# Early loads, shared TensorE idle time, one loop moved to other engines, and a new hand-over from the keys' stage to the last attention, in an eight-core gated cross-attention and mixture-of-experts kernel

## The chip, the cores and the metric

The kernel runs on the 8 cores of one Trainium2 chip. Each core has five engines with an instruction queue each: TensorE (PE, with its weight loads PEld), VectorE (DVE), ScalarE (ACT), GpSimd (POOL) and SyncE (SP), which here issues all transfers. The queues meet at semaphores. The metric is the device time of the slowest core in microseconds; lower is better. The eight cores do the same work on eight batch entries and never wait for each other.

## The reference

The input `x` is 8 batches x 56 tokens x 256, with a context of 1500 tokens x 256 for each batch. Four layers follow, each a gated cross-attention and a gated mixture of experts:

```python
x = x + jnp.tanh(g_xattn[0]) * _L0_xattn_ref(_layernorm(x), ctx_2048, mask, ...)  # softmax, scores clipped at 50
x = x + jnp.tanh(g_ffn[0]) * _L0_ffn_ref(_layernorm(x), ...)    # 8 experts of width 96, best 2
x = x + jnp.tanh(g_xattn[1]) * _L1_xattn_ref(_layernorm(x), ctx_2048, ctx_2048, ...)  # 4 key groups, a bias linear in the distance
x = x + jnp.tanh(g_ffn[1]) * _L1_ffn_ref(_layernorm(x), ...)    # 32 experts of width 96, best 8
x = x + jnp.tanh(g_xattn[2]) * _L2_xattn_ref(_layernorm(x), ctx_2048, ...)        # linear attention, below
x = x + jnp.tanh(g_ffn[2]) * _L2_ffn_ref(_layernorm(x), ...)    # 8 experts of width 176, best 2, and a shared one
x = x + jnp.tanh(g_xattn[3]) * _L3_xattn_ref(_layernorm(x), ctx_2048, ...)        # 8-bit steps, below
x = x + jnp.tanh(g_ffn[3]) * _L3_ffn_ref(_layernorm(x), ...)    # 16 experts of width 128, best 2, and two shared ones
```

Linear attention (layer 2) has no softmax. The features are `f(a) = where(a > 0, a + 1, exp(a))`, which is `relu(a) + exp(min(a, 0))`; the keys' features are summed against the values over all tokens, once, and by themselves:

```python
q, k = f(query @ Wq.T), f(kv @ Wk.T)
kv_summary = einsum('bhsd,bhse->bhde', k, v); k_sum = k.sum(axis=-2)
out = (q @ kv_summary) / (q . k_sum + 1e-6) * sigmoid(query @ Wg.T + bg) @ Wo.T
```

In layer 3 queries, keys, values and softmax weights are rounded to steps of a scale (`_fq_sym`, `_fq_unsigned`). Queries of every batch see the keys of all batches, 8 x 1500 of them, and the values' scale is a maximum over them all.

## The kernel before

**Stages.** Every core runs x0, f0, x1, f1, x2, f2, keys, x3, f3 (x for attention, f for experts). A stage writes PE's, ACT's, DVE's, POOL's and SP's instructions by hand, in program order of each engine; nothing reorders them. Tokens lie as two halves of 64 (`TP`), one for each half of a pair of experts or heads. The context has 12 tiles of 125 keys (`KP`, `KN`), or thirds of 500 (`KC`). A `Norm` is a layer norm on DVE and ACT with two transposes on PE (L191); PE waits for it at the start of each stage.

**x0.** SP loads the whole context first, then x, constants, `pair_sum`, and x0's key weights `wk` and bias `bk` (L122 to L541). PE waits for `wk`, `bk` and the context, projects keys for head half 0 and then 1 (L571), and values (L576). In the attention loop PE computes scores of a chunk of 125 keys for all 16 heads (`scores`, L585, two PSUM banks), DVE clips them (L685), ACT takes the exponential (L657), PE weighs the values (L594). There are two pairs of banks, so `scores(n)` waits for the clip of chunk n-2. After it PE finishes the denominators (L608), the output projection (L614) and two of three key projections of x1 (L777, L778).

**Ffn.** A loop over pairs of experts: `up` (gate and up matmuls, L323, L328), on ACT the gate's function, on DVE the product, then `turn` (transposes, L336) and `down` (L343). Four banks hold `up` results; `turn` lags `up` by LEAD = 2 pairs and `down` by 3. Weights have a ring of buffers that `Weights.sync` refills when `down` is done.

**x1.** One pass of scores only for row maxima (PE L830, DVE L894), then shifted scores and exponentials (PE L845, L852). The PE waits for the chosen maxima (L835).

**x2.** All 12 tiles in the stage: PE projects keys and values of a tile (L960), ACT does Relu, DVE copies values with a column of ones (L1035), takes min(a, 0) (L1038), ACT Exp, DVE adds (L1030), PE sums features against values and ones (L967). Then the summary is masked, multiplied with the queries' features (L987) and projected (L992).

**keys.** 16 slabs of 750 keys: PE projects (L1236), ACT takes, DVE finds scales and rounds to int16 and casts to bf16, POOL multiplies back to step times scale (`khat`, L1346), PE transposes (L1246), ACT, DVE and POOL split each value in 3 bf16 parts, SP stores them in DRAM as `k_parts` (3, 256, 12000). Behind the loop the two last slabs' transposes come, then the values' scale: transposes (L1274), maximum, a diagonal, one broadcast matmul (L1278), and `row_ready`.

**x3.** 96 chunks (8 head pairs x 12 chunks of 1000 keys). `first` computes scores of a chunk with 3-part keys, 96 rows deep (L1518), for DVE's maxima (L1655); once a head pair's 12 chunks are through, its bias is known, and `second` (the same matmuls) feeds ACT's exponential (L1616), whose steps PE turns (L1541) and weighs (L1552). `first` runs 14 chunks ahead (AHEAD). Keys come back from `k_parts` in slots of two chunks, three transfers a slot.

**keep_busy** emits identity matmuls whose result nobody reads (L75); before, only x3's end and f3 call it.

## Time and profile before

| | us |
|---|---|
| median of 3 runs | 698.29 |
| lowest, highest | 695.77, 699.02 |
| profiled execution | 694.88 |
| its span (slowest core, core 3) | 693.1 |
| spans of all cores | 685.7 to 693.1 |

| engine | busy, share of the span |
|---|---|
| PE | 603.1 us, 87% |
| DVE | 450.6 us, 65% |
| ACT | 389.5 us, 56% |
| POOL | 244.4 us, 35% |

The profile is a record of the profiled execution on its slowest core, so every time below is set against 694.88 us, of which 1.8 us lie around the span. Stretches of the timeline are named by their start in us from the span's start. TensorE's granted clock is 1.00 at 2.4 GHz and 0.50 at 1.2 GHz.

### The profile page before, as it was taken

How to read it: one execution, taken by the hardware profiler on the slowest of the kernel's cores; microseconds unless marked ns; L12 is line 12 of the kernel's file. 1: busy time of each engine (PE TensorE's matmuls, PEld its weight loads, DVE VectorE, ACT ScalarE, POOL GpSimd, SP SyncE). 2: the span in 40 equal slices, each digit the busy share in tenths (PEclk: the TensorE clock that was granted, in tenths of full speed). 3: DMA queues.
4: the chain of work that ended last, by engine and by line, in shares of the span. 5: the costliest groups of instructions: out<-in, count | busy, mean ns of one | idle time of the engine just before them, and what ended most of it. 6: DMA issues, size and time to landing. Idle time of an engine off the chain costs nothing.

```text
span 693.1 us, 11536 instructions; the slowest of 8 cores (685.7 to 693.1 us)
## 1 busy us (share of the span) xinstructions
PE 603.1 (87%) x4213; PEld 316.8 (46%) x4213; DVE 450.6 (65%) x796; ACT 389.5 (56%) x649; POOL 244.4 (35%) x228
## 2 busy tenths in 40 slices
PE   3977887969896989899899999837999999999897
PEld 1555352435485544344344444321455554554443
DVE  1264538032255337988778989868799999998352
ACT  3234330742334365677577777630688888888921
POOL 2000000000000001354544555533688988889500
PEclk9998667769998699999999999955799999999999
DMA  8991040006930212265855657358233333338202
GB/s 236 270 255 28 1 120 16 2 0 169 255 99 0 66 57 89 85 159 137 162 147 145 189 132 173 110 134 225 74 111 113 114 112 113 110 109 264 86 1 96
DMA packets 52310, 82.52 MB, mean 119 GB/s; under 512 B 7368, under 2 KB 39084, under 8 KB 52254
## 3 DMA queue, kind: packets, MB, share of 16 engines
q1 hardware_dynamic: 52254, 81.78, 44.1%
q8 instruction: 34, 0.56, 0.3%
q14 instruction: 22, 0.18, 0.1%
HBM read 63.27 MB, written 18.49 MB: 118 GB/s over the span
## 4 chain that ended last, share of the span: by engine, by line
PE 60%; DVE 21%; DMA 8%; ACT 5%; issue 3%; POOL 1%; SPq 1%; ACTq 0%; DVEq 0%; POOLq 0%
PE banks L1518 12%; PE banks L1236 11%; PE banks L1541 7%; DVE k_whole L1370 4%; PE banks L323 3%; DVE k_scale L1365 3%; PE banks L960 3%; PE banks L343 3%; PE banks L1552 3%; DMA k_ctx<-in_all_ctxT 2%; DMA w_down<-in_f_w_down 2%; DVE x_largest L894 2%; PE banks L571 2%; PE banks L576 2%; DMA k_parts<-k_part 2%
## 5 line engine op out<-in xcount | busy, mean ns | idle before, releaser
L1236 PE MATMUL banks<-k_wkv,k_ctx 128*125 128x512 f32 x384 | 172.6, 598 | 4.1 <-DMA k_ctx<-in_all_ctxT 2.8
L1616 ACT ACTIVATE x_steps<-banks,x_bias,q_pair_scale 128x1000 uint16<-128x1000 f32 x96 | 113.6, 1183 | 44.0 <-PE banks L1518 41.4
L1655 DVE TENSOR_REDUCE x_largest<-banks 128x1 f32<-128x500 f32 x192 | 121.6, 672 | 11.1 <-PE banks L1518 11.0
L1518 PE MATMUL banks<-x_kS,q_qS 96*128 96x500 bf16 x384 | 121.9, 401 | 6.4 <-DMA x_kS<-k_parts 3.0
L1346 POOL TENSOR_TENSOR k_k<-k_scale,k_whole 125x1536 f32<-125x1536 f32 x16 | 44.9, 2808 | 230.5 <-DVE k_whole L1371 230.5
L1236 PEld LDWEIGHTS banks<-k_wkv,k_ctx 128*125 128x125 f32 x384 | 70.0, 189 | 83.4 <-issue 76.5
L1641 POOL TENSOR_TENSOR x_v_steps<-values,k_row 125x256 f32<-125x256 f32 x96 | 68.7, 725 | 31.9 <-DVE values L1678 31.9
L1646 POOL TENSOR_SCALAR values<-x_v_steps 125x256 bf16<-125x256 f32 x72 | 76.9, 1068 | 6.3
L1343 POOL TENSOR_TENSOR k_part<-k_rest,k_part 128x750 bf16<-128x750 f32 x32 | 49.9, 1562 | 64.0 <-ACT k_part L1305 51.8
L1541 PE MATMUL banks<-ident,x_steps 128*128 128x128 bf16 x768 | 59.4, 221 | 7.0 <-ACT x_r8T L1626 2.4
L1294 ACT ACTIVATE k_k<-banks 125x512 f32<-125x512 f32 x48 | 28.7, 597 | 54.9 <-PE banks L1236 54.9
L1541 PEld LDWEIGHTS banks<-ident,x_steps 128*128 128x128 bf16 x768 | 47.8, 98 | 21.4 <-issue 15.1
L1287 ACT ACTIVATE banks<-k_bkv 125x1024 f32<-125x1024 f32 x48 | 49.5, 1033 | 3.5 <-PE banks L1225 2.9
L1518 PEld LDWEIGHTS banks<-x_kS,q_qS 96*128 96x128 bf16 x384 | 32.4, 99 | 39.9 <-DVE x_largest L1655 9.2
L1667 DVE CAST x_r8T<-banks 125x896 bf16<-125x896 uint16 x64 | 39.6, 619 | 14.7 <-PE banks L1541 14.4
L1357 DVE TENSOR_REDUCE k_row<-values 125x256 f32<-125x1536 f32 x16 | 45.5, 2846 | 0.0
L1246 PE MATMUL banks<-ident,k_k 125*128 125x125 f32 x192 | 28.2, 286 | 15.8 <-DVE k_rest L1376 15.8
L1365 DVE TENSOR_REDUCE k_scale<-k_k 125x96 f32<-125x1536 f32 x16 | 28.1, 1753 | 19.7 <-ACT values L1295 19.6
L323 PE MATMUL banks<-w_in,xnT 128*64 128x192 f32 (+2 forms) x288 | 38.2, 407 | 3.0 <-DMA w_down<-in_f_w_down 3.0
L403 DVE SCALAR_TENSOR_TENSOR h<-banks,w_pair,act_g 128x96 f32<-128x96 f32 (+2 forms) x39 | 12.2, 322 | 41.4 <-ACT act_g L381 41.3
L1246 PEld LDWEIGHTS banks<-ident,k_k 125*128 125x128 f32 x192 | 22.9, 148 | 35.6 <-issue 35.3
L387 ACT ACTIVATE hT<-banks 96x128 f32<-96x128 f32 (+2 forms) x39 | 10.7, 274 | 48.4 <-PE banks L336 48.4
(277 smaller groups left out, 839.7 us busy)
## 6 DMA issues: line engine op xcount, KB each, us to landing
k_parts<-k_part SPq DMA_DIRECT2D x48, 375.0 KB, 5.0
x_kS<-k_parts SPq DMA_DIRECT2D x144, 125.0 KB, 2.5
k_ctx<-in_all_ctxT SPq DMA_DIRECT2D x16, 750.0 KB, 6.5
w_in<-in_f_w_in SPq DMA_DIRECT2D x20, 384.0 KB
w_down<-in_f_w_down SPq DMA_DIRECT2D x20, 192.0 KB
w_in<-in_f_w_in SPq DMA_DIRECT2D x10, 352.0 KB
w_in<-in_f_w_in SPq DMA_DIRECT2D x6, 512.0 KB
w_down<-in_f_w_down SPq DMA_DIRECT2D x10, 176.0 KB
```

The lines of the kernel that those rows point to most:

```text
L323: last = nc.tensor.matmul(self.up_ps[i % self.UP_RING][t * TP:(t + 1) * TP], P.xnT[:, c, t * TP:(t + 1) * TP], w_in[:, t, c, 0:2 * F], sta ...
L1236: last = nc.tensor.matmul(self.kv_ps[t // 2 % self.PAIR_RING][:, t % 2, :], self.ctx[s % self.CTX_RING][:, c, j * KP:(j + 1) * KP], self.w ...
L1246: last = nc.tensor.transpose(self.turn_ps[:, j // 3, (j % 3) * KP:(j % 3 + 1) * KP], self.k[s % self.K_RING][:, j, h * 128:(h + 1) * 128], ...
L1287: nc.scalar.activation(self.kv_ps[q % self.PAIR_RING], self.bkv[0:KP].unsqueeze(1).broadcast_to([KP, 2, 2 * D]), ACT.Copy).then_inc(self.s ...
L1343: nc.gpsimd.tensor_tensor(self.part[2][:, h], self.rest[h][:], self.part[1][:, h], ALU.subtract).then_inc(self.part2_done, 1)
L1365: link(nc.vector.tensor_reduce(self.scale[r][:], self.heads(self.k[s % self.K_RING][:]), X_AXIS, ALU.max, apply_absolute_value=True))
L1518: return nc.tensor.matmul(bank, self.queries.qS[:, g // self.NC, :], slot[:, at:at + KC], start=True, stop=True)
L1541: last = nc.tensor.transpose(self.turn_ps[:, i, :], bits[:, i * KP:i * KP + 128], P.ident16[:])
L1616: nc.scalar.activation(self.steps[g % 2][:, 0:self.CHUNK].rearrange("p (k n) -> p k n", k=2), self.score_ps[g % 2], ACT.Exp, bias=self.bia ...
L1641: nc.gpsimd.tensor_tensor(self.v_steps[g % 2][:], self.keys.v32[:, c * self.TILES:(c + 1) * self.TILES, p * 2 * HD:(p + 1) * 2 * HD], self ...
L1646: nc.gpsimd.tensor_scalar(self.v8[:, c * self.TILES:(c + 1) * self.TILES, p, :], self.v_steps[g % 2][:], ROUND, -ROUND, ALU.add, ALU.add)\
L1655: nc.vector.tensor_reduce(self.largest[:, p % 2, 2 * c + k:2 * c + k + 1], self.first_bank(g, k), X_AXIS, ALU.max).then_inc(self.max_done, 1)
```

## The change

Eight parts, in the order of the program.

1. **x0's start.** `first_loads` (wk, the first third of the context, bk) go ahead of everything; the other two thirds and `pair_sum` follow x and the constants. Projections go third by third. Three constants are waited for in place of four.
2. **x0's attention.** Three pairs of score banks; `scores(n)` waits for the clip of chunk n-3. x1's two constant rows of keys become three bf16 rows, with a bf16 pick.
3. **x2 spread.** Its tiles 0 to 7 are projected and summed in f0, x1 and f1: PE's `project`/`summarise` are put ahead of norms, behind x1's first pass and in f1's pair loop. The features are made by ACT (two Relus, one Exp, one Copy) and POOL (the add, and a running sum in place of the column of ones); DVE is out of it. The sums stay in bank 7 and are added up without a start flag, so ACT clears the bank (`clear_sums`). Tiles 8 to 11 remain in x2.
4. **Ffn.** LEAD = 3, banks (0, 1, 4, 5), accumulator in bank 7.
5. **x1.** Its score ring has three slots in place of four.
6. **keys to x3.** The last slab's cast, the diagonal and the row copy go from DVE to ACT; the last transposes are interleaved with the first three chunks of `first`, DVE's maxima of two chunks move up, slots 0 to 4 and 6 are loaded between the last stores, and the last slab's first part has a buffer of its own.
7. **x3.** `k_parts` becomes (256, 3, 12000), so that one transfer loads the 96 rows of a slot. The first 14 chunks run in the order 0 to 9, 12, 13, 10, 11.
8. **keep_busy** acts only once `bridging` is set, ahead of the keys' stage. New calls stand at the keys' end, in x3's first chunks and at f3's end; those in earlier stages emit nothing.

```diff
     def keep_busy(self, n, bank):
-        for _ in range(n):
+        for _ in range(n if self.bridging else 0):
...
-    UP_BANKS, LEAD = (0, 1, 7, 5), 2
+    UP_BANKS, LEAD = (0, 1, 4, 5), 3
...
+    def first_loads(self, sp):
+        sp.dma_start(self.wk[:], dram["x0_wk"].rearrange("(c p) n -> p c n", p=128)).then_inc(self.wk_loaded, 16)
+        sp.dma_start(P.ctxT[:, :, 0:KC], ctxT[:, :, 0:KC]).then_inc(self.wk_loaded, 16)
+        sp.dma_start(self.bk[:], dram["x0_bk"]).then_inc(self.wk_loaded, 16)
...
-        self.score_ps = [P.ps[:, 3 + 2 * p:5 + 2 * p, :] for p in range(2)]
+        self.score_ps = [P.ps[:, b:b + 2, :] for b in (3, 5, 1)]
...
         scores(0)
+        scores(1)
         for n in range(KN):
-            if n + 1 < KN:
-                scores(n + 1)
+            if n + 2 < KN:
+                scores(n + 2)
             weigh(n)
...
+    def gpsimd(self, pool):
...
+        for n in range(KN):
+            pool.wait_ge(self.exp_done, self.exps(n))
+            nc.gpsimd.tensor_tensor(self.fk[:, r], self.fk[:, r], self.pos[:, r], ALU.add).then_inc(self.fk_done, 1)
+            if n < KN - 1:
...
+                nc.gpsimd.tensor_tensor(self.fsum[:], self.fsum[:], self.fk[:, r], ALU.add).then_inc(self.fsum_done, 1)
...
-        self.kT_dram = P.nc.dram_tensor("k_parts", (3, D, B * T), BF16).ap()
+        self.kT_dram = P.nc.dram_tensor("k_parts", (D, 3, B * T), BF16).ap()
...
+        s = self.SLABS - 1
+        turn(s - 1, 0)
...
+        P.keep_busy(9, 5)
+        turn(s - 1, 1)
...
+        for g in range(2):
+            for k in range(2):
+                x3.first(pe, g, k)
+        turn(s, 0)
+        P.keep_busy(2, 5)
...
-        for g in range(self.AHEAD):
+        for g in self.FIRST_ORDER[self.EARLY:]:
             for k in range(2):
+                P.keep_busy(2 - k, 5)
                 first(g, k)
-            if g >= self.AHEAD - 2:
-                second(g - self.AHEAD + 2)
+        P.keep_busy(4, 5)
+        for g in range(2):
+            second(g)
...
                 x0.tensor(pe, x1)
-                f0.tensor(pe)
-                x1.tensor(pe)
-                f1.tensor(pe)
+                f0.tensor(pe, x2)
+                x1.tensor(pe, x2)
+                f1.tensor(pe, x2)
                 x2.tensor(pe)
                 f2.tensor(pe)
-                keys.tensor(pe)
+                P.bridging = True
+                keys.tensor(pe, x3)
```

TensorE's queue at the start of x0's attention (`qblk` holds the queries, `probs` the exponentials). Before:

```order
L585 MATMUL banks<-x_qblk,x_kT 125x224 [waits x0_values_taken,x0_v_fill,x0_keys_taken,x0_qblk_ready]
L585 MATMUL banks<-x_qblk,x_kT 125x224 x7
L594 MATMUL banks<-x_probs,x_v 32x56 [waits x0_exp_done]
L594 MATMUL banks<-x_probs,x_v 32x56 x15
L585 MATMUL banks<-x_qblk,x_kT 125x224 [waits x0_clip_done]
L585 MATMUL banks<-x_qblk,x_kT 125x224 x3
```

and now:

```order
L631 MATMUL banks<-x_qblk,x_kT 125x224 [waits x0_v_fill,x0_values_taken,x1_v_taken,x0_keys_taken,x0_qblk_ready]
L631 MATMUL banks<-x_qblk,x_kT 125x224 x11
L640 MATMUL banks<-x_probs,x_v 32x56 [waits x0_exp_done]
L640 MATMUL banks<-x_probs,x_v 32x56 x15
L631 MATMUL banks<-x_qblk,x_kT 125x224 [waits x0_clip_done]
L631 MATMUL banks<-x_qblk,x_kT 125x224 x3
```

Three chunks of scores stand ahead of the first weighing, in place of two, and from there the scores run one chunk further ahead.

TensorE's queue in x2's tile loop (`x_wkv` are the key and value weights, `x_fk` or `x_feature` the features). Before, one of ten like rounds:

```order
L960 MATMUL banks<-x_wkv,ctxT 125x256 [waits x2_low_done,x2_v_done]
L960 MATMUL banks<-x_wkv,ctxT 125x256 x3
L967 MATMUL banks<-x_vx,x_fk 128x129 [waits x2_fk_done]
L967 MATMUL banks<-x_vx,x_fk 128x129
```

and now, one of three rounds:

```order
L1044 MATMUL banks<-x_wkv,ctxT 125x256 [waits x2_k_taken]
L1044 MATMUL banks<-x_wkv,ctxT 125x256
L1044 MATMUL banks<-x_wkv,ctxT 125x256 [waits x2_v_taken]
L1044 MATMUL banks<-x_wkv,ctxT 125x256
L1053 MATMUL banks<-x_feature_v,x_feature 128x128 [waits x2_v_taken,x2_fk_done]
L1053 MATMUL banks<-x_feature_v,x_feature 128x128
L1053 MATMUL banks<-x_feature_v,x_feature 128x128 [waits x2_v_taken,x2_fk_done]
L1053 MATMUL banks<-x_feature_v,x_feature 128x128
```

POOL's queue, empty in that stage before, holds pairs like this:

```order
L1143 TENSOR_TENSOR x_feature<-x_feature,x_feature_pos 125x256 [waits x2_exp_done]
L1147 TENSOR_TENSOR x_feature_sum<-x_feature_sum,x_feature 125x256 [waits x2_fsum_done,x2_fk_done]
```

Each round projects one tile and sums two, so the tiles made ahead are caught up with, and the sums wait for POOL where they waited for DVE.

TensorE's queue behind the keys' loop (`k_k` is the slab times scale, `k_vmax` the values' maxima). Before:

```order
L1246 MATMUL banks<-ident,k_k 128x125 [waits k3_rest_done,k3_part0_done]
L1246 MATMUL banks<-ident,k_k 128x125 x5
L1274 MATMUL banks<-ident,k_vmax 128x125 [waits k3_vmax_turned]
L1274 MATMUL banks<-ident,k_vmax 128x125
L1278 MATMUL banks<-k_vdiag,k_ones 125x128 [waits k3_diag_done]
L1278 MATMUL banks<-k_vdiag,k_ones 125x128
L1518 MATMUL banks<-x_kS,q_qS 128x500 [waits k3_row_ready,x3_k_loaded0,q3_qS_ready,x3_loaded]
```

and now:

```order
L1372 MATMUL banks<-ident,k_k 128x125 [waits k3_rest_done,k3_part0_done]
L1372 MATMUL banks<-ident,k_k 128x125 x5
L1684 MATMUL banks<-x_kS,q_qS 128x500 [waits x3_k_loaded0,q3_qS_ready]
L1684 MATMUL banks<-x_kS,q_qS 128x500 x3
L1372 MATMUL banks<-ident,k_k 128x125 [waits k3_rest_done,k3_part0_done,k3_khat_done]
L1372 MATMUL banks<-ident,k_k 128x125 x5
L76 MATMUL banks<-ident 128x512 x2
L1408 MATMUL banks<-ident,k_vmax 128x125 [waits k3_vmax_turned]
L1408 MATMUL banks<-ident,k_vmax 128x125
```

The first chunks' scores no longer wait for `row_ready` and stand between the last slabs' transposes.

## Rows read from the trace of the kernel before

**Rows 1.** Stages: length, busy PE PEld DVE ACT POOL (instructions), PE clock, DMA share, GB/s.
```profile
0.00:80.90 80.90, 60.25 (x593) 35.45 (x594) 32.26 (x72) 25.28 (x33) 5.17 (x10) 0.92 0.64 169
80.90:97.50 16.60, 13.46 (x66) 6.92 (x65) 6.33 (x27) 7.79 (x20) 0.42 (x2) 0.79 0.08 19
97.50:149.30 51.80, 40.90 (x280) 19.07 (x280) 18.90 (x27) 19.05 (x30) 0.00 (x0) 0.75 0.16 40
149.30:186.40 37.10, 30.70 (x216) 16.89 (x216) 10.69 (x42) 11.62 (x40) 0.00 (x0) 0.85 0.71 171
186.40:223.70 37.30, 32.33 (x178) 27.33 (x178) 19.82 (x57) 15.13 (x35) 0.00 (x0) 0.93 0.29 73
223.70:248.20 24.50, 20.96 (x142) 12.51 (x142) 8.73 (x38) 7.78 (x27) 0.00 (x0) 0.75 0.26 86
248.20:447.00 198.80, 190.46 (x578) 89.98 (x576) 163.27 (x162) 140.65 (x203) 84.35 (x42) 0.99 0.52 132
447.00:489.50 42.50, 23.08 (x62) 8.60 (x62) 32.71 (x56) 9.68 (x14) 18.47 (x16) 0.55 0.62 155
489.50:666.00 176.50, 168.11 (x1945) 89.31 (x1946) 148.62 (x286) 144.89 (x224) 135.95 (x159) 0.98 0.39 118
```

**Rows 2.** Timeline of x0's start: start, length, engine, line, operation, [idle before].
```profile
11.79 13.10 PE L571 MATMUL banks<-ctxT,x_wk 128*128 128x500 f32 x24 [11.79 <-DMA x_bk<-in_x_bk]
...
24.73 0.38 PE L191 MATMUL banks<-ident,xn 128*128 128x128 f32 x2
```

**Rows 3.** Groups by line, x0's attention, 40.6 to 66.3 us: busy, mean, idle.
```profile
L685 DVE TENSOR_SCALAR x_clipped<-banks 125x896 f32<-125x896 f32 x12 | 13.0, 1091 | 9.4 <-PE banks L585 9.4
L585 PE MATMUL banks<-x_qblk,x_kT 64*125 64x224 f32 x96 | 12.0, 372 | 0.7 <-DVE x_v L678 0.7
...
L594 PE MATMUL banks<-x_probs,x_v 125*32 125x56 f32 x384 | 7.7, 223 | 6.9 <-ACT x_probs L657 6.9
```

**Rows 4.** Timeline of x1: DVE's maxima, PE's wait for them, scores at two clocks.
```profile
106.91 13.37 DVE L894 TENSOR_REDUCE x_largest<-banks 128x2 f32<-128x1000 f32 x12 [2.23 <-PE banks L830]
...
120.55 1.23 PE L835 MATMUL banks<-ident,x_pick 128*128 128x128 f32 x4 [3.53 <-DVE x_pick L896]
...
128.25 1.12 PE L845 MATMUL banks<-x_qx_shifted,x_kx 32*125 32x224 f32 x8
...
132.76 0.74 PE L845 MATMUL banks<-x_qx_shifted,x_kx 32*125 32x224 f32 x8
```

**Rows 5.** Timeline of f1 and of f3: PE's waits for weights.
```profile
175.52 0.87 PE L323 MATMUL banks<-w_in,xnT 128*64 128x192 f32 x8 [1.12 <-DMA w_down<-in_f_w_down]
...
684.07 1.08 PE L323 MATMUL banks<-w_in,xnT 128*64 128x256 f32 x8 [0.26 <-DMA w_down<-in_f_w_down]
```

**Rows 6.** Timeline of x2: PE.
```profile
189.20 1.10 PE L975 MATMUL banks<-xnT,x_wq 128*128 128x64 f32 x8 [0.52 <-ACT xnT L178]
...
210.22 1.89 PE L960 MATMUL banks<-x_wkv,ctxT 128*125 128x256 f32 x8
...
212.40 1.89 PE L960 MATMUL banks<-x_wkv,ctxT 128*125 128x256 f32 x8
...
215.63 1.34 PE L967 MATMUL banks<-x_vx,x_fk 125*128 125x129 f32 x8 [0.89 <-DVE x_fk L1030]
```

**Rows 7.** The page's costliest groups: POOL's addition of 125 x 256, in x3.
```profile
L1641 POOL TENSOR_TENSOR x_v_steps<-values,k_row 125x256 f32<-125x256 f32 x96 | 68.7, 725 | 31.9 <-DVE values L1678 31.9
```

**Rows 8.** Timeline from the keys' last slabs to x3's first turn.
```profile
454.74 1.49 PE L1246 MATMUL banks<-ident,k_k 125*128 125x125 f32 x6 [5.70 <-DVE k_rest L1376]
...
469.53 9.46 DVE L1655 TENSOR_REDUCE x_largest<-banks 128x1 f32<-128x500 f32 x16 [0.94 <-PE banks L1518]
...
480.34 3.73 PE L1518 MATMUL banks<-x_kS,q_qS 96*128 96x500 bf16 x8 [3.04 <-DMA x_kS<-k_parts]
...
489.57 1.01 PE L1541 MATMUL banks<-ident,x_steps 128*128 128x128 bf16 x8 [0.36 <-DVE x_steps L1690]
```

**Rows 9.** The page's DMA issues: the load of x3's keys.
```profile
x_kS<-k_parts SPq DMA_DIRECT2D x144, 125.0 KB, 2.5
```

551 lines of the change are left out of this document (345 added, 206 removed).

## The prediction, on record before the changed kernel ran

> **What bounds the kernel now.** I read the busy time by stage first [rows 1]. PE is busy for 0.7 to 0.96 of every stretch but one, so the time goes where PE is busy at half clock, or waits. More than half of the time is in two loops that the change hardly touches: the keys' slabs, where PE is busy for 190.46 of 198.8 us at clock 0.99, and x3, 168.11 of 176.5 us at 0.98. The rest of the rows show three kinds of loss. (a) The clock: 0.75 in x1 and f2, 0.79 in f0, 0.85 in f1, 0.55 in the hand-over from keys to x3. With two levels a mean of 0.75 over 51.8 us says that 25.9 us ran at 1.2 GHz. (b) Plain waits: PE's first matmul starts at 11.79 us, released by a transfer [rows 2]; in x0's attention PE waits 6.9 us for the exponential [rows 3]. (c) Work in the wrong place: x2 is a PE loop, 32.33 busy of 37.3 us, while x1 next door leaves PE idle, for example 3.53 us ahead of the chosen maxima [rows 4].
>
> **The change part by part,** against the profiled 694.88 us.
>
> *x0's start.* PE needs wk, bk and the context; bk is the eighth transfer, behind 2.1 MB by the sizes of the tiles, and lands at 11.79 us [rows 2]. Of the 1.5 MB context a third now goes first, so some 0.77 MB lie ahead of bk (128x2x256 and 128x2x500 floats). If the whole time went by bytes, that would be 11.79 x 0.77 / 2.1 = 4.3 us; if 4 us of it were fixed, 6.9 us. I take 6.5, near the upper end, since issue and landing of the three transfers don't shrink with the bytes. The projections last 13.10 us [rows 2] and keep their count; the next loads are then due, so not all of 5.3 us may survive. Gain 5.0 (4 to 6).
>
> *x0's attention.* 12 chunks take 25.7 us. PE is busy for 12.0 + 7.7 = 19.7 us of it, DVE 13.0 us [rows 3]: no engine is full, the chain scores, clip, exponential, weighing is what turns, with two chunks in flight. With three in flight PE becomes the bound: the first weighing still comes after some 3.4 us, in which three chunks of scores are done in place of two, and then 9 x 1.0 us of scores and 12 x 0.5 to 0.6 of weighings: 19.5 us. Gain 6.2 (4.5 to 7).
>
> *x0's tail and f0.* x1's constant rows lose their fp32 passes (about 1 us of the projections), f0's norm no longer waits behind a projection's take on ACT, and PE comes to f0 with less idle time behind it. f0 ran 2 x 0.21 x 16.6 = 7.0 us at half clock [rows 1]. Its idle time of 3.1 us is filled by a tile of x2 (a tile's projection is 1.7 to 1.9 us, below), which is no cost as long as it ends before the norm. LEAD 3 removes PE's waits for the transposes' inputs but adds one pipeline step. Gain 3.0 (0.5 to 5.5).
>
> *x1.* Its first pass is bound by DVE, 13.37 us for twelve maxima [rows 4]; three ring slots in place of four leave that. Of the 25.9 us at half clock the other 22 or so hold the query projection, the start of the second pass and the tail. Eight score records take 1.12 us at half and 0.74 us soon after [rows 4]. PE is busy for 0.79 of the stage, so full clock everywhere would save at most 22.5 x 0.79 / 2 = 8.9 us. The tiles put ahead of the norm, into the 3.53 us and behind the denominators keep PE fed at just the three places where it stood; but a projection that is late delays the norm, the pick or the output. I take 5.7 (1 to 7.5).
>
> *f1.* PE waits for weights here, 1.12 us at one pair [rows 5], and DMA is busy for 0.71 of the stage [rows 1]. Faster PE work buys nothing: three more tiles (5.2 us of PE) go into these waits, one more tile and a sum (2.2 us) stand ahead of the norm, and LEAD 3 lets `down` free each weight buffer one pair later. Net 0 (1 faster to 3 slower).
>
> *x2.* A tile costs 212.40 - 210.22 = 2.18 us of PE [rows 6]; queries and gates start at 189.20 and the last sum ends at 216.97. Of the 12 tiles 4 are left to project, the first ahead of the norm. PE's floor from 189.20: 2.1 us for queries and gates, 3 x 1.73 for projections, 8 x 0.44 for sums, to 200.0. But the sums of tiles 4 to 11 wait for POOL, which first gets ACT's exponential of four tiles at once, about 1 us, hence 190.4, and then does 8 additions and 7 running sums of 125 x 256. The nearest row is one of the same shape, 725 ns [rows 7]. It ran beside a DVE that was busy for 148.62 of 176.5 us [rows 1], which here is nearly idle, so my bounds are a quarter below it and a tenth above, 0.55 and 0.8 us, and I take 0.70: 10.5 us and gaps, to 201.3. Then the last sum, and the column sums as four matmuls of one column, 1 to 1.9 us: 203.9. What came after the sums before, 6.7 us to the stage's end at 223.7, comes after it now, plus 0.6 as more of it falls behind idle PE: 211.2. Gain 12.5 (11 to 14.3). DVE's part is off the path.
>
> *f2.* Like f0 and f1: one more step of 0.8 us, later buffers, less waiting. Loss 0.8 (2 slower to 1 faster).
>
> *The keys' loop.* Nothing is removed; PE-bound at 12.4 us a slab. 0.
>
> *The hand-over.* Before [rows 8]: PE waits 5.70 us for DVE until 454.74, the maxima start at 469.53 only behind `row_ready`, PE waits 3.04 us for a slot of keys until 480.34, and the first turn comes at 489.57. Now ACT has the last cast (it is busy for 9.68 of 42.5 us [rows 1], so this hides) and `khat` of slab 15 comes some 2 us later, but two of the 14 chunks' maxima are done before `row_ready`. 12 chunks remain at 2 x 0.59 us (9.46 us for 16 [rows 8]), 14.2 us from about 467: 481, plus the bias and the first exponential as before: first turn at 485.3. That is 4.3 us, and 1.8 us more if the first chunks of x3 no longer run at half clock. Gain 6.0 (3 to 9).
>
> *x3 and f3.* One transfer of 96 rows for three of 32: 48 issues for 144, both hidden. f3 waits 0.26 us for weights late in its loop [rows 5]; with LEAD 3 that load starts 0.8 us later and one step is added. Loss 1.5 (0.5 to 2).
>
> Sum: 5.0 + 6.2 + 3.0 + 5.7 + 0 + 12.5 - 0.8 + 0 + 6.0 - 1.5 = 36.1 us, so 658.8 in a run like the profiled one. That run was 3.4 us under the median of 698.29; against the median the change gives **662.2**, and I forecast 662.
>
> **A rule against it.** In x1 the eight score records cost 1.12 us at 0.50 and 0.74 us at 1.00 [rows 4], in both cases behind a wait. The Trainium skill, TensorE: Matmul & The Clock Gate, Part 1, says that "the default state is throttled, and activity releases the throttle"; its section on why this matters for kernels asks for no idle gaps between bursts. The trace agrees where the clock is 0.75. By that rule a change without filler ahead of the keys could keep its half-clock stretches, since filled gaps are real work that ends, and the waits behind it may just move. What that would cost here is rival 1.
>
> **The rivals.**
> 1. *The clock stays where it was* in the early stages and the hand-over. Then x0's tail and f0 give 0 in place of 3.0, x1 gives 1.0 in place of 5.7, the hand-over loses its 1.8: 9.5 us less, 671.7. For it: f0 and x1 have short matmuls and many small waits, and the last one in x1, for the output's factors, is filled by one tile only. Against it: the three filled gaps are the longest of x1.
> 2. *Transfers share the engines.* If what is issued behind bk takes its share, bk lands hardly earlier: x0's start gives 1 us, not 5: 666. For it: DMA is at 0.64 over the whole stage. Against it: bk and the 2.1 MB ahead of it landed by 11.79 us, while SP had by then queued x0's value, query and output weights behind them.
> 3. *Everything at its upper end,* POOL at 0.55 us, the clock full from x0 to f2: 50.8 us, 647.5.
> 4. *Slower than before: the keys' slots.* If a slot in one transfer of 375 KB is spread badly over the DMA engines, x3 becomes bound by it. It has 48 slots in 176.5 us, 3.68 us each; a part of 125 KB landed in 2.5 us [rows 9], three in parallel. The loop is unharmed up to 3.68 us a slot; beyond it each slot costs its excess 48 times, and from 3.68 + 36.1 / 48 = 4.43 us a slot (85 GB/s) the kernel is slower than before; at 5 us it would be 662 + 63 = 725. Against it: the DMA engines are busy for 0.39 there and moved 118 GB/s [rows 1], so they have more than twice that in hand, and rows of 4000 bytes stay whole.
> 5. *It doesn't do what it says:* PE's idle time in f0 and x1 is not where the tiles are put, they end after the norm, and are paid in full: 4 tiles x 2.2 us give back 8.8 us: 671.
>
> **How the numbers follow.** Forecast (655 to 669) 0.55; rival 1 0.17; rival 2 0.07; rival 3, under 655, 0.10; rival 5 0.06; rival 4 0.03; gains of a few us only, by several of these, 0.02. The range reaches from 652 to 674, which leaves out about half of rival 3 and the last two. A measurement of this kernel can tell about 0.5% from no change, 3.5 us: faster by more 0.95, within 0.02, slower by more 0.03.
>
> **What would show it.** In the profile after: PE's first matmul starts at 6.5 us; x0's attention takes under 20.5 us; the clock in x1's stretch is above 0.85; POOL's additions last 0.6 to 0.8 us and x2 takes 25 us from x's arrival; f1 takes its 37 us as before; keys' loop and x3 keep 198.8 and 176.5 us within 1 us; from the end of the slabs' loop to the first turn it takes about 38 us where it took 42.5. Wrong would be: x3 longer by over 2 us (rival 4), a clock of 0.75 in x1 (rival 1), PE's start past 9 us (rival 2).

## The result and the profile after

The changed kernel takes 664.83 us (median of 10 runs) where the kernel before takes 695.84 us in the same comparison: ratio 0.956, interval 0.953 to 0.959. That is 4.4% faster, about 31 us. The forecast was 662, from a sum of 36.1 us; as a ratio it was 0.948, just below the interval. The time lies inside the stated range.

This view of the changed kernel lists span and mean clock of each core (three of the eight):

```profile
core 5: 661.7 us, clock 0.948
core 6: 659.0 us, clock 0.959
core 7: 647.9 us, clock 0.970
```

Before, the spans ran from 685.7 to 693.1 us, mean 690.9. Now they run from 647.9 to 661.7, mean 655.6. The mean core gained 35.3 us, nearly the 36.1 of the sum; the slowest core, which is the metric, gained 31.4. Between these two profiles the spread grew from 7.4 to 13.8 us; other executions of the kernel before, below, spread as far.

The busy time by stage, slowest core (core 5): length, busy PE, PEld, DVE, ACT, POOL, clock, DMA share, GB/s. It answers to [rows 1]:

```profile
0.00:70.50 70.50, 55.16 (x595) 33.81 (x595) 32.22 (x71) 26.19 (x34) 5.17 (x10) 0.98 0.73 192
70.50:84.60 14.10, 12.05 (x72) 7.66 (x72) 6.35 (x29) 8.22 (x23) 0.66 (x3) 0.85 0.26 70
84.60:132.90 48.30, 44.72 (x314) 24.40 (x313) 18.98 (x26) 23.51 (x45) 5.76 (x8) 0.80 0.12 32
132.90:173.40 40.50, 36.21 (x259) 21.39 (x258) 10.69 (x42) 14.92 (x53) 0.00 (x0) 1.00 0.69 170
173.40:197.60 24.20, 17.96 (x104) 14.69 (x102) 5.57 (x19) 11.75 (x28) 10.70 (x15) 0.84 0.36 90
197.60:224.90 27.30, 22.90 (x140) 13.16 (x141) 8.72 (x38) 7.80 (x27) 0.00 (x0) 0.69 0.23 77
224.90:423.60 198.70, 191.58 (x580) 90.19 (x579) 163.36 (x164) 140.61 (x203) 84.25 (x42) 0.99 0.51 132
423.60:458.60 35.00, 25.85 (x113) 10.90 (x112) 30.29 (x49) 11.50 (x18) 19.34 (x17) 0.90 0.71 187
458.60:634.15 175.55, 167.19 (x1945) 88.57 (x1946) 148.46 (x286) 145.16 (x224) 135.52 (x158) 0.99 0.40 119
```

A stage ends, here and below, with the end of the DVE row that writes `x` (L762, L449, L983, L1171 and L1899 after; the like before), the keys' stage and its hand-over together with x3's first turn. Doing this on every core gives medians:

| stage | before, us | after, us | gain | forecast |
|---|---|---|---|---|
| x0 | 81.1 | 70.4 | 10.7 | with f0: 14.2 |
| f0 | 16.6 | 12.8 | 3.8 | |
| x1 | 51.8 | 48.1 | 3.7 | 5.7 |
| f1 | 36.8 | 40.4 | -3.6 | 0 |
| x2 | 37.2 | 24.2 | 13.0 | 12.5 |
| f2 | 24.5 | 22.3 | 2.2 | -0.8 |
| keys and hand-over | 239.6 | 233.5 | 6.1 | 6.0 |
| x3 | 175.9 | 174.7 | 1.2 | 0 |
| f3 | 25.1 | 26.3 | -1.2 | -1.5 |
| sum | 688.6 | 652.7 | 35.9 | 36.1 |

On the chips of the later runs many cores, those of the kernel before too, ran most of the keys' loop at a granted clock of 0.82 to 0.92 in place of 1.00 and took up to 219 us for 194.6, which is why the experiments below are read by stage, over the cores whose keys' stage with its hand-over stayed under 245 us.

The sum agrees in part by luck: f1 gained 3.6 us less than forecast and x1 2.0 less, f2 3.0 more and x3 1.2 more. Reading the rows stage by stage:

*x0* answers to [rows 2] and [rows 3]. In the timeline PE starts at 7.51 us, where 11.79 was before; then the groups by line from 35.8 to 57.1 us:

```profile
7.51 1.20 PE L617 MATMUL banks<-ctxT,x_wk 128*128 128x500 f32 x1 [7.51 <-DMA x_bk<-in_x_bk]
```

```profile
L736 DVE TENSOR_SCALAR x_clipped<-banks 125x896 f32<-125x896 f32 x12 | 13.0, 1091 | 4.9 <-PE banks L631 4.5 <-ACT x_probs L707 0.3
L631 PE MATMUL banks<-x_qblk,x_kT 64*125 64x224 f32 x96 | 12.2, 371 | 1.2 <-DVE x_v L731 0.7 <-issue 0.5
L640 PE MATMUL banks<-x_probs,x_v 125*32 125x56 f32 x384 | 7.2, 216 | 2.1 <-ACT x_probs L707 2.1
```

PE's wait for the exponential fell from 6.9 to 2.1 us: from 35.9 to 56.7 the loop takes 20.8 us, 1.3 more than I gave it. The first weighing comes 3.4 us in, as forecast; what I left out are waits of 0.34 and 0.89 us for the last two exponentials and a pause of 0.47 us. As medians over the eight cores, x0's 10.7 us divide like this: PE starts at 7.0 us in place of 13.2 (5.7 to 8.4 where it was 11.8 to 14.0), which is 5.5 us where the attention starts; the attention takes 20.8 us for 25.5, which is 4.7; the rest is 0.4.

*x1.* Behind the first pass a projection and two sums stand in PE's queue ahead of the pick's turn. The pick, DVE's choice of the maxima, is ready at 106.49 us (timeline, core 5):

```profile
104.93 3.37 PE L1044 MATMUL banks<-x_wkv,ctxT 128*125 128x256 f32 x8
106.31 0.18 DVE L972 TENSOR_REDUCE x_pick<-x_largest 128x8 f32<-128x24 f32 x1
108.14 1.06 PE L1053 MATMUL banks<-x_feature_v,x_feature 125*128 125x128 f32 x8
109.03 0.61 PE L897 MATMUL banks<-ident,x_pick 128*128 128x128 f32 x4
```

PE turns it 2.5 us after it is ready, where the kernel before did so within 0.1 us. On the eight cores the delay is 2.0 to 3.6 us. The wait of 3.53 us [rows 4] was long enough for these pieces at full clock only if they start at once; the projection starts 1.6 us ahead of the pick, since with three slots in the score ring the last scores wait for one maximum more (1.1 us) than with four.

*f1.* Late in its loop a pair looks like this in the timeline (projection of an x2 tile, up, turn, down, next projection):

```profile
151.24 1.13 PE L1044 MATMUL banks<-x_wkv,ctxT 128*125 128x256 f32 x4
...
152.29 0.87 PE L336 MATMUL banks<-w_in,xnT 128*64 128x192 f32 x8
...
153.10 0.31 PE L349 MATMUL banks<-ident,h 128*96 128x128 f32 x1
...
153.34 0.65 PE L356 MATMUL banks<-w_down,hT 96*64 96x256 f32 x4
...
154.83 1.13 PE L1044 MATMUL banks<-x_wkv,ctxT 128*125 128x256 f32 x4 [0.83 <-ACT x_feature_v L1107]
```

No wait for weights is left, and a pair takes 2.7 us, or 3.6 where the projection also waits for ACT to take the tile before (0.83 us, one bank for all early tiles). The waits for weights that should have hidden this were no longer than 1.12 us [rows 5], and they were few. These are the other three of the kernel before (timeline, core 3):

```profile
170.47 0.87 PE L323 MATMUL banks<-w_in,xnT 128*64 128x192 f32 x8 [0.50 <-DMA w_down<-in_f_w_down]
...
172.69 0.87 PE L323 MATMUL banks<-w_in,xnT 128*64 128x192 f32 x8 [0.52 <-DMA w_down<-in_f_w_down]
...
177.79 1.54 PE L323 MATMUL banks<-w_in,xnT 128*64 128x192 f32 x8 [0.57 <-DMA w_down<-in_f_w_down]
```

All four add up to 2.7 us (2.5 to 3.8 us on the eight cores, in four to six waits). Six half tiles of 1.13 us were put there.

*x2.* POOL is a chain without a gap, and PE waits for it at the end:

```profile
186.24 0.72 POOL L1143 TENSOR_TENSOR x_feature<-x_feature,x_feature_pos 125x256 f32<-125x256 f32 x1
...
187.01 0.71 PE L1053 MATMUL banks<-x_feature_v,x_feature 125*128 125x128 f32 x4 [0.77 <-POOL x_feature L1143]
...
188.49 0.71 PE L1053 MATMUL banks<-x_feature_v,x_feature 125*128 125x128 f32 x4 [0.77 <-POOL x_feature L1143]
...
189.63 0.54 PE L1079 MATMUL banks<-x_ones,x_feature 125*128 125x1 f32 x2
```

From the q projection (176.22) to the last column sum's end it takes 14.0 us; the forecast said 14.7 (189.20 to 203.9).

*The clock* falls less often than before, but it falls: windows of the slowest core (core 5).

```profile
80.00:86.00 6.00, 5.48 (x19) 3.40 (x18) 1.94 (x7) 3.49 (x9) 0.00 (x0) 0.54 0.80 206
...
90.00:106.00 16.00, 15.41 (x52) 6.60 (x52) 13.65 (x13) 0.00 (x0) 1.28 (x2) 0.52 0.02 5
106.00:132.90 26.90, 24.30 (x240) 13.87 (x239) 3.67 (x7) 19.90 (x35) 2.91 (x4) 0.97 0.00 1
188.00:206.00 18.00, 11.70 (x65) 8.98 (x66) 8.32 (x35) 5.13 (x11) 0.44 (x1) 0.55 0.00 1
206.00:216.00 10.00, 8.45 (x74) 4.83 (x72) 2.06 (x7) 2.43 (x12) 0.00 (x0) 0.96 0.42 124
216.00:230.00 14.00, 12.20 (x41) 4.88 (x38) 5.79 (x19) 5.10 (x12) 0.00 (x0) 0.54 0.15 62
```

It is at 1.2 GHz for nearly all of 90 to 106 us, and at full speed from there to the end of x1, through the second pass and the output; in the kernel before it stood at half in the second pass from 120 to 130 us and at the stage's end from 144 us on. In x2's end, behind 11.70 of 18 us of PE work, it falls and stays down into f2. The stretch from 216 to 230 is one that cores 5 and 6 have and the six others don't: f2 takes 27.3 and 27.1 us there and 22.1 to 23.7 elsewhere. That is most of what the slowest core lacks. Ahead of it stands a wait for weights, of 1.55 and 1.45 us, the clock falling behind it:

```profile
215.68 0.82 PE L336 MATMUL banks<-w_in,xnT 128*64 128x176 f32 x8 [1.55 <-DMA w_down<-in_f_w_down]
```

In the ten kept profiles at LEAD 3 without identities in f2, 13 cores of 80 take 27 us or more there, and each has a wait for weights of 1.4 to 2.1 us; no core of the kernel before or of e2, with LEAD 2, waits for weights in f2.

*The hand-over* on core 0, timeline: PE's wait for the sixth slot of keys. It answers to the wait of 3.04 us in [rows 8]:

```profile
445.03 0.60 PE L1684 MATMUL banks<-x_kS,q_qS 96*128 96x500 bf16 x1 [3.22 <-DMA x_kS<-k_parts]
```

The keys' loop itself went from 195.8 to 194.6 us (median over cores, to the end of the last projection), the hand-over from 43.2 to 38.6. The loop's 1.2 us are no gain that can be told: in r_changed, the same kernel, it takes 196.3.

### The profile page after: what moved, and what is told of

Read it like the earlier page. It is cut to its first block, busy times and chain, and to the rows that moved or that the text cites. A ratio compares the mean times of both kernels' runs of the same rounds, so it can differ in the third digit from the quotient of the medians.

```text
span 661.7 us, 11563 instructions; the slowest of 8 cores (647.9 to 661.7 us)
## 1 busy us (share of the span) xinstructions
PE 597.3 (90%) x4271; PEld 315.5 (48%) x4271; DVE 433.7 (66%) x754; ACT 397.3 (60%) x677; POOL 261.4 (40%) x252
## 4 chain that ended last, share of the span: by engine, by line
PE 52%; issue 18%; DVE 14%; DMA 7%; ACT 4%; POOL 4%; SPq 0%; ACTq 0%; POOLq 0%; DVEq 0%
PE banks L1684 13%; PE banks L1362 12%; PE banks L1716 7%; DMA k_ctx<-in_all_ctxT 3%; PE banks L1727 3%; DVE k_whole L1528 2%; DVE x_largest L1831 2%; PE banks L336 2%; PE banks L622 2%; PE banks L1372 2%; PE banks L617 2%; DVE k_scale L1523 2%; DMA w_down<-in_f_w_down 2%; PE banks L631 2%; PE banks L356 1%
## 5 line engine op out<-in xcount | busy, mean ns | idle before, releaser
L1684 PE MATMUL banks<-x_kS,q_qS 96*128 96x500 bf16 x384 | 117.5, 385 | 6.6 <-DMA x_kS<-k_parts 3.9
L1504 POOL TENSOR_TENSOR k_k<-k_scale,k_whole 125x1536 f32<-125x1536 f32 x16 | 44.9, 2806 | 104.5 <-DVE k_whole L1533 99.4
L1818 POOL TENSOR_TENSOR x_v_steps<-values,k_row 125x256 f32<-125x256 f32 x96 | 68.7, 726 | 24.4 <-DVE values L1856 24.4
L1498 POOL TENSOR_TENSOR k_part<-k_rest,k_part 128x750 bf16<-128x750 f32 x32 | 50.3, 1575 | 58.3 <-ACT k_part L1444 53.4
L1432 ACT ACTIVATE k_k<-banks 125x512 f32<-125x512 f32 x48 | 28.7, 598 | 52.7 <-PE banks L1362 52.7
L1684 PEld LDWEIGHTS banks<-x_kS,q_qS 96*128 96x128 bf16 x384 | 32.1, 98 | 35.7 <-issue 8.7
L1143 POOL TENSOR_TENSOR x_feature<-x_feature,x_feature_pos 125x256 f32<-125x256 f32 x12 | 8.8, 735 | 99.8 <-ACT x_feature L1113 99.8
L436 DVE SCALAR_TENSOR_TENSOR h<-banks,w_pair,act_g 128x96 f32<-128x96 f32 (+2 forms) x39 | 12.2, 322 | 46.2 <-ACT act_g L403 46.1
L1523 DVE TENSOR_REDUCE k_scale<-k_k 125x96 f32<-125x1536 f32 x16 | 28.0, 1753 | 20.9 <-ACT values L1433 20.8
L409 ACT ACTIVATE hT<-banks 96x128 f32<-96x128 f32 (+2 forms) x39 | 10.7, 275 | 50.2 <-PE banks L349 50.2
L336 PE MATMUL banks<-w_in,xnT 128*64 128x192 f32 (+2 forms) x288 | 32.1, 359 | 2.4 <-DMA w_down<-in_f_w_down 2.2
## 6 DMA issues: line engine op xcount, KB each, us to landing
w_down<-in_f_w_down SPq DMA_DIRECT2D x10, 176.0 KB
```

The source lines that it names most:

```text
L336: last = nc.tensor.matmul(self.up_ps[i % self.UP_RING][t * TP:(t + 1) * TP], P.xnT[:, c, t * TP:(t + 1) * TP], w_in[:, t, c, 0:2 * F], sta ...
L1498: nc.gpsimd.tensor_tensor(self.part[2][:, h], self.rest[h][:], self.part[1][:, h], ALU.subtract).then_inc(self.part2_done, 1)
L1504: nc.gpsimd.tensor_tensor(self.heads(self.k[s % self.K_RING]), self.wide(self.scale[s % 2]), self.heads(self.steps[s % 2]), ALU.mult)\
L1684: return self.P.nc.tensor.matmul(bank, self.queries.qS[:, g // self.NC, :], slot[:, at:at + KC], start=True, stop=True)
L1818: nc.gpsimd.tensor_tensor(self.v_steps[g % 2][:], self.keys.v32[:, c * self.TILES:(c + 1) * self.TILES, p * 2 * HD:(p + 1) * 2 * HD], self ...
```

## The experiments

Each changes one thing of the changed kernel. They are read by stage, as medians over the cores named under the table. The changed kernel was measured twice more beside them as a control:

> The changed kernel once more, as the measure for the runs beside it on the same chip. Stages, as medians over the cores, within 0.5 us of the first profile (x0 70.4, f0 12.8, x1 48.2, f1 40.4, x2 24.2, f2 22.3, x3 174.7, f3 26.3 us), save for the keys' stage if this chip's memory is slower.

> The changed kernel again, as the measure for the three beside it on the same chip: stages as in its first profile, ratio to the kernel before 0.953 to 0.959.

| us | x0 | f0 | x1 | f1 | x2 | f2 | keys, hand-over | x3 | f3 |
|---|---|---|---|---|---|---|---|---|---|
| changed, first profile | 70.4 | 12.8 | 48.1 | 40.4 | 24.2 | 22.3 | 233.5 | 174.7 | 26.3 |
| r_changed | 71.2 | 14.0 | 48.5 | 40.4 | 23.9 | 22.5 | 234.9 | 174.7 | 26.4 |
| r_changed_b | 71.2 | 13.3 | 48.1 | 40.4 | 24.2 | 22.6 | 234.8 | 174.7 | 27.7 |
| e1, identities everywhere | 70.7 | 12.5 | 46.7 | 40.5 | 22.4 | 21.9 | (241.6) | 174.7 | 26.5 |
| e2, LEAD 2 | 71.9 | 14.7 | 49.5 | 39.4 | 23.9 | 23.5 | (240.4) | 174.7 | 24.6 |
| e3, two chunks in flight | 77.5 | 14.0 | 46.2 | 40.4 | 24.3 | 22.1 | (244.2) | 174.6 | 25.8 |
| e4, old order of loads | 75.2 | 14.0 | 46.1 | 40.4 | 23.6 | 22.2 | (242.0) | 174.7 | 26.4 |
| e5, five tiles ahead | 70.2 | 14.0 | 48.4 | 38.7 | 27.2 | 22.7 | 233.2 | 174.7 | 26.2 |
| e6, no running sum | 70.3 | 14.0 | 48.4 | 40.4 | 22.2 | 22.5 | 234.4 | 174.7 | 26.2 |
| e7, no identities in the hand-over | 70.9 | 14.1 | 45.4 | 40.4 | 24.4 | 22.4 | 233.4 | 176.0 | 26.4 |
| e8, first chunks late | 71.0 | 13.8 | 48.5 | 40.4 | 23.7 | 22.7 | 232.6 | 174.7 | 25.6 |
| e9, three transfers | 70.4 | 14.1 | 48.4 | 40.4 | 24.2 | 22.9 | 234.2 | 174.7 | 25.9 |
| c1, e1 with LEAD 3, 2, 3, 2 | 71.0 | 12.7 | 47.0 | 39.4 | 22.3 | 22.1 | 231.8 | 174.7 | 25.0 |

The cores are all eight in the first profile, r_changed, e6, e7 and e9; 4 and 5 in r_changed_b; 0 to 5 in e1; 0, 1, 4 and 5 in e2; 0, 2 and 3 in e3; 6 alone in e4; 2, 3, 6 and 7 in e5; 0 to 3, 6 and 7 in e8; 0, 1 and 4 to 7 in c1. e1 to e4 ran on one chip, where the changed kernel itself was not measured; their numbers in brackets hold a slower keys' loop. Over all eight cores x0 is 71.0 in e1, 77.0 in e3 and 76.5 in e4.

The controls say what a stage's median can tell: 0.3 us in x3, f1 and x2, 0.8 in x0, 1.4 in f0, f3 and the keys' stage. r_changed missed its expectation, 0.5 us around the first profile, with 0.8 more in x0 and 1.2 more in f0; r_changed_b gave no ratio to the kernel before.

x1 takes 44.5 to 46.2 us on 23 of the 80 cores of the changed kernel and of e3 to e9, 47.5 to 49.0 on 55 and 50.2 or 50.3 on two, so its median may jump by 3 us without any cause in the edit, as in e3, e4 and e7. The traces show what the levels are. On the cores that kept a clock of 0.94 or more through x1 the pick is turned 0.3 us after it is ready; on the others, whose clock was at half in the first pass, 2.0 to 3.6 us after. Why one core keeps the clock there and another does not stays open.

**e1: identities everywhere.**

```diff
-        self.bridging = False
+        self.bridging = True
```

> The changed kernel with its identity matmuls switched on in all stages. In the trace of the changed kernel TensorE's clock is 0.50 for about 20 us in x1, 16 us from x2's end into f2 and 4 us in x0's tail. Theory A: these stretches come from the waits that are left, and identities in them keep the clock up: x1 falls from 48 to 43 or 44 us, f2 to 22 us on every core, 5 to 9 us less in all, ratio to the kernel before 0.944 to 0.950. Theory B: the identities stand in TensorE's queue ahead of what the critical chain waits for, and give back what the clock brings: within 1.5 us of the changed kernel, ratio 0.954 to 0.958.

Ratio 0.946, interval 0.942 to 0.951. By the stages the identities that are left out ahead of the keys would have been worth 4 to 5 us: f0 1.0, x1 1.6, x2 1.6, f2 0.5 less than the controls, and no core above 23.6 us in f2, where the changed kernel has cores with 27. x2's part is clear, f0's and x1's are no larger than what the controls or the two levels make by themselves. One core of e1 waits 1.87 us for weights in f2, at a clock of 1.00, and takes 23.6. In the windows of core 3:

```profile
83.00:92.00 9.00, 7.96 (x47) 4.30 (x45) 4.43 (x11) 4.13 (x11) 2.86 (x4) 1.00 0.81 205
92.00:102.00 10.00, 10.00 (x35) 3.71 (x33) 10.00 (x10) 0.00 (x0) 0.00 (x0) 0.58 0.01 2
...
170.00:216.00 46.00, 42.34 (x287) 27.14 (x285) 15.09 (x58) 19.31 (x55) 10.70 (x15) 1.00 0.32 96
```

The clock is 1.00 from 170 to 216 us on this core, all of x2 and f2, and 1.00 through f2 on all eight. It still falls in x1's first pass on five of the eight cores. The pass itself loses nothing, as DVE is busy for 10.00 of 10 us, but the tile behind it does: these five turn the pick 2.5 to 4.1 us after it is ready and take 46.7 to 48.3 us for x1, while the three cores that kept the clock turn it 0.7 us after and take 44.8 or 44.9. Theory A holds for x2 and f2, with less than its 5 to 9 us in all, and not for x1, which fell to 46.7 and not to 43 or 44. From 170 to 216 us the trace agrees with the rule that the prediction quoted from the Trainium skill (TensorE: Matmul & The Clock Gate, Part 1): where the gaps were filled, the clock stayed. In x1's first pass the rows show PE busy for 10.00 of 10 us at a clock of 0.58, so busy rows alone don't promise it.

**e2: LEAD 2.**

```diff
-    UP_BANKS, LEAD = (0, 1, 4, 5), 3
+    UP_BANKS, LEAD = (0, 1, 4, 5), 2
```

> The changed kernel with LEAD 2 in all four expert stages, as before the change. Theory A (the prediction's): LEAD 3 costs one step of 0.8 us in each of f1, f2 and f3 and gains it only in f0: 1.5 to 3 us faster than the changed kernel, ratio 0.951 to 0.954. Theory B: TensorE's wait for the product and the transposed copy is longer with two tiles less between them, a pair of f1 then takes over 1.48 us: 3 to 6 us slower than the changed kernel, ratio 0.960 to 0.964.

Nearer to theory A: f1 is 1.0 us and f3 1.8 us faster with LEAD 2. The traces show how. In f1 the two waits for ACT's take of x2's tile, 0.83 and 0.74 us, are gone. In f3 PE waits 0.7 to 1.9 us for weights on every core of the first profile, and in e2 not at all on seven cores and 0.27 us on one: with LEAD 3 `down` frees the buffers later. f2 is 22.7 us on five of eight cores, where most of the controls' cores have 22.1, but none of e2's cores reaches 27. f0's median over all eight cores, 14.2 us for 12.8 to 14.0, tells nothing. Ratio 0.952.

**e3: two chunks in flight, e4: old order of loads.**

```diff
-            wait(pe, self.clip_done, n - 2)
+            wait(pe, self.clip_done, n - 1)
...
         scores(0)
-        scores(1)
         for n in range(KN):
-            if n + 2 < KN:
-                scores(n + 2)
+            if n + 1 < KN:
+                scores(n + 1)
```

```diff
-                x0.first_loads(sp)
+                x0.second_loads(sp)
                 setup.sync(sp)
-                x0.second_loads(sp)
+                x0.first_loads(sp)
```

> The changed kernel with x0's scores one chunk ahead of the weighing and not two, as before the change. Theory A (the prediction's): 6.2 us come back, x0's attention takes 25.7 us again, ratio 0.963 to 0.966. Theory B: the loop's gain came from elsewhere (the bf16 rows, the loads): under 2 us slower than the changed kernel.

> The changed kernel with the loads in about the old order: two thirds of the context, pair_sum, x and the constants first, then x0's key weights, the first third and the bias. Theory A (the prediction's): TensorE starts at 11.8 us in place of 7.5, and all of it reaches the end: 4.3 us slower, ratio 0.961 to 0.963. Theory B: later loads (values' weights, mask) bound x0 anyway: under 1.5 us slower.

Against e1 on the same chip (x0 71.0 over all cores) e3 costs 6.0 us and e4 5.4. Of e3's 6.0 the attention itself is 5.3 (25.3 us for 20.0 as medians), the rest lies behind it. Theory A holds for both by the stage. The ratios, 0.957 (0.952 to 0.963) and 0.959 (0.953 to 0.965), lie above e1's 0.946 but cannot be set against the changed kernel, which did not run on this chip; they do not settle it. In e3 PE waits for the exponential as long as before, and in e4 it starts late again (groups by line of e3, core 1; timeline of e4, core 5):

```profile
L640 PE MATMUL banks<-x_probs,x_v 125*32 125x56 f32 x384 | 7.5, 221 | 6.3 <-ACT x_probs L706 6.3
```

```profile
12.77 2.03 PE L617 MATMUL banks<-ctxT,x_wk 128*128 128x500 f32 x2 [12.77 <-DMA x_bk<-in_x_bk]
```

Over the cores e4 starts at 11.5 to 13.0 us, median 12.7, where the kernel before starts at a median of 13.2: no later. Of the 5.7 us between this and the changed kernel's 7.0, 5.4 reach the stage's end. The sum of both, 11.4 us, is 0.7 more than x0 gained in the median (10.7); that difference was not taken apart.

**e5: five tiles ahead.** f1 carries tile 4 only.

```diff
-    EARLY, EARLY_EXP, RING = 8, 4, 8
+    EARLY, EARLY_EXP, RING = 5, 4, 8
...
-                at = i - self.LATE_WEIGHTS
-                if at < 2 * (x2.EARLY - x2.EARLY_EXP - 1):
-                    x2.project(pe, x2.EARLY_EXP + 1 + at // 2, at % 2)
-                else:
-                    x2.summarise(pe, x2.EARLY_EXP - 1)
+                if i == self.n // 2 - 1:
+                    x2.summarise(pe, x2.EARLY_EXP - 1)
...
-            for m in (2 * n - 14, 2 * n - 13):
-                self.summarise(pe, m)
+            self.summarise(pe, n - 2)
```

> The changed kernel with only tiles 0 to 4 of x2 done ahead: f1 carries tile 4 alone, tiles 5 to 7 are back in x2. Theory A (the prediction's): f1's weight loads hide the three tiles, f1 stays at 40 us, and x2 gets longer by 3 x 1.7 us less what POOL hides, 4 to 5 us: the kernel is 4 us slower than the changed one. Theory B: the three tiles made f1 bound by TensorE, 2.7 to 3.4 us a pair where weights come every 2.43 us: f1 falls by 3 to 4 us to 36.5 to 37.5, x2 grows by 3 to 5 us, and the kernel stays within 1.5 us of the changed one.

f1 takes 35.9 to 39.3 us on seven cores and 43.3 on one (median 38.7, which is 1.7 less; over all eight 38.3, 2.1 less), x2 rises by 3.0 to 27.2. It lies between the theories, nearer to B: by the two stages together the kernel is 0.9 to 1.3 us slower, where theory A had 4, so more than half of what x2 wins by three tiles less, f1 had paid. The waits for weights are back, five of them on core 6 (timeline), between 0.43 and 1.02 us and 3.3 us in all:

```profile
157.77 0.87 PE L336 MATMUL banks<-w_in,xnT 128*64 128x192 f32 x8 [0.80 <-DMA w_down<-in_f_w_down]
...
161.13 0.87 PE L336 MATMUL banks<-w_in,xnT 128*64 128x192 f32 x8 [1.02 <-DMA w_down<-in_f_w_down]
```

Each wait is shorter than the 1.13 us of half a tile that was put there, and together they are half of what was put there. Of x2's 13.0 us gain some 2 are therefore only moved.

**e6: no running sum.** The sum of the keys' features over the tiles on POOL is left out, so layer 2's denominator has the last tile alone. With it go the waits for it, PE's ahead of the column sums and ACT's ahead of a reused buffer:

```diff
-        pe.wait_ge(self.fsum_done, KN)
+        pe.wait_ge(self.fsum_done, 1)
...
-        wait(act, self.fsum_done, n - self.RING + 2 if n >= self.RING else 0)
...
-            if n < KN - 1:
-                pool.wait_ge(self.fk_done, n + 1)
-                pool.wait_ge(self.fsum_done, n + 1)
-                nc.gpsimd.tensor_tensor(self.fsum[:], self.fsum[:], self.fk[:, r], ALU.add).then_inc(self.fsum_done, 1)
```

> The changed kernel without POOL's running sum of the keys' features, so the denominator of layer 2 takes the last tile alone: this part of the computation is left out. POOL has 8 additions in x2 in place of 15. Theory A (the prediction's): POOL bounds x2, its chain of 15 x 0.73 us ends about 1 us behind TensorE's work, so x2 loses 1 to 3 us. Theory B: TensorE and ACT bound it: under 0.5 us.

x2 takes 22.2 us, 1.7 to 2.0 less than the controls. Theory A: POOL, whose additions PE waited for in the changed kernel (0.77 us twice), ends last no longer. Its first six additions now run as one chain, and from then on it waits for ACT (timeline, core 1):

```profile
174.88 4.19 POOL L1142 TENSOR_TENSOR x_feature<-x_feature,x_feature_pos 125x256 f32<-125x256 f32 x6 [45.13 <-ACT x_feature L1112]
...
180.67 0.73 POOL L1142 TENSOR_TENSOR x_feature<-x_feature,x_feature_pos 125x256 f32<-125x256 f32 x1 [1.60 <-ACT x_feature L1112]
...
183.29 0.73 POOL L1142 TENSOR_TENSOR x_feature<-x_feature,x_feature_pos 125x256 f32<-125x256 f32 x1 [1.90 <-ACT x_feature L1112]
```

**e7: no identities in the hand-over.** `bridging` is set only behind x3's first chunks.

```diff
-                P.bridging = True
                 keys.tensor(pe, x3)
...
+        P.bridging = True
         for g in range(2):
             second(g)
```

> The changed kernel without identity matmuls from the keys' last slabs to x3's last first-pass chunk ahead of the loop. Theory A: they keep the clock up through the hand-over, and without them it falls as before (0.55 over the stretch) and the stretch from the keys' start to the first turn is 1.5 to 3 us longer. Theory B: the matmuls there wait for DVE and transfers anyway: under 0.7 us longer.

The stretch to the first turn is 1.5 us shorter than in its control and equal to the first profile (233.4 to 233.5), and the hand-over alone takes 38.7 us for 38.6 and 38.9: theory B there. But x3 is 1.3 us longer, 176.0 for 174.7 (175.5 to 176.6 on the eight cores), about what it took in the kernel before (175.9). The windows of core 0, this run and then the control on the same chip:

```profile
420.00:454.00 34.00, 20.16 (x60) 7.58 (x61) 28.72 (x48) 10.19 (x15) 17.74 (x16) 0.60 0.69 189
454.00:470.00 16.00, 15.77 (x170) 8.66 (x167) 13.57 (x25) 13.29 (x22) 10.69 (x13) 0.91 0.41 104
```

```profile
420.00:454.00 34.00, 23.83 (x101) 9.98 (x99) 28.11 (x47) 7.71 (x11) 17.64 (x16) 0.85 0.80 190
454.00:470.00 16.00, 14.17 (x162) 7.63 (x161) 12.82 (x25) 14.15 (x22) 9.91 (x13) 1.00 0.37 97
```

The clock is 0.60 in place of 0.85 over the hand-over, and it doesn't change when the first turn comes, as PE waits there for DVE and for transfers; it matters in the first chunks of x3's loop, where PE is the bound. The identities buy x3's 1.3 us, not the hand-over's.

**e8: first chunks late.** The scores of chunks 0 to 2 and DVE's maxima of two of them go behind the values' scale and the last subtraction.

```diff
-        for g in range(2):
-            for k in range(2):
-                x3.first(pe, g, k)
         turn(s, 0)
...
-        for k in range(2):
-            x3.first(pe, 2, k)
         P.keep_busy(2, 5)
         turn(s, 1)
...
         last.then_inc(self.row_done, 1)
+        for g in range(3):
+            for k in range(2):
+                x3.first(pe, g, k)
...
-        x3.maxima(dve, 0)
...
-        x3.maxima(dve, 1)
         rest(s, 1)
+        x3.maxima(dve, 0)
+        x3.maxima(dve, 1)
```

> The changed kernel with the first three chunks' scores of x3 behind the values' scale and not between the last transposes, and DVE's two maxima behind its last subtraction. Theory A (the prediction's): the chain from there to the first turn is the maxima of 14 chunks on DVE, two of them are now in it again: keys' start to first turn 2 to 3 us longer. Theory B: the keys' slots loaded last (the stores of the last slab) decide: under 0.7 us.

Nothing is lost: 232.6 us to the first turn for 234.8 in the control (two cores, 233.5 and 236.1) and 233.5 in the first profile, the hand-over alone 38.1 for 38.6 to 38.9 in the two profiles with eight cores. Below 0.7 us, as theory B has it. The trace shows what happens. In the changed kernel these scores stand in PE's queue ahead of the last slab's transposes and wait for the first slot of keys (2.4 to 5.5 us on the eight cores of the first profile), so that the last transposes start 16.0 to 19.4 us behind the slabs' loop, by how late the slot is; in e8 they start after 16.1 on five of the six cores. Four maxima of 0.59 us moved ahead should save 2.4 us; that the later transposes take just these back is argued from the order, not shown by a run.

**e9: three transfers for one.**

```diff
-        sp.dma_start(self.kS[r], self.keys.kT_dram[p * 2 * HD:(p + 1) * 2 * HD, :, c * self.CHUNK:(c + self.SLOT) * self.CHUNK].rearrange("d x t -> (d x) t")).then_inc(self.k_loaded[r], 16)
+        flat = self.keys.kT_dram[p * 2 * HD:(p + 1) * 2 * HD, :, c * self.CHUNK:(c + self.SLOT) * self.CHUNK].rearrange("d x t -> (d x) t")
+        for y in range(3):
+            sp.dma_start(self.kS[r][32 * y:32 * (y + 1)], flat[32 * y:32 * (y + 1)]).then_inc(self.k_loaded[r], 16)
```

> The changed kernel with the 96 rows of a keys' slot loaded by three transfers of 32 rows in place of one. Theory A (the prediction's): both are hidden behind 9 slots, x3 stays at 174.7 us as a median over the cores and the hand-over within 0.7 us. Theory B (rival 4 or its mirror): one transfer lands later (3.4 us) than three did (2.5 us), so the first slots come later and the hand-over gets 1 to 2 us shorter with three.

x3 174.7 us as in nearly every other run, the hand-over 38.2 for 38.6 to 38.9: theory A. The page of the changed kernel says how far off rival 4 was: a slot of 375 KB lands 3.4 us after its issue, where it could take 3.68 us each without harm and there are nine in flight. It answers to [rows 9]:

```profile
x_kS<-k_parts SPq DMA_DIRECT2D x48, 375.0 KB, 3.4
```

**c1: the better version.** e1 with LEAD 2 in f1 and f3 alone.

```diff
-        self.bridging = False
+        self.bridging = True
...
         self.routing, self.per, self.biased = routing, per, biased
+        self.LEAD = 2 if k % 2 else 3
```

> The changed kernel with its identity matmuls on in all stages and LEAD 3 in f0 and f2 but 2 in f1 and f3. From the runs so far: identities bring 1.8 us in x2, 0.8 us in f2 (and the 5 us by which some cores are late there), 1.5 to 3 us in x1; LEAD 2 brings 1.0 us in f1 and 1.7 us in f3. Theory A (the terms add): 6 to 11 us less than the changed kernel, ratio 0.939 to 0.947. Theory B (what is won is lost again on another core or in the next wait): under 4 us less.

By the stages the terms add: 646.0 us as a sum of stage medians, where the first profile and the controls have 652.7, 656.5 and 657.0: 7 to 11 us less. But 1.7 to 3.1 of it lie in the keys' stage, in which c1 has the same instructions as the changed kernel, so 5 to 8 us are what the edit can have brought. Core 6, x1 and f2:

```profile
81.40:128.10 46.70, 44.00 (x325) 22.92 (x324) 19.02 (x27) 23.93 (x46) 5.75 (x8) 0.89 0.15 39
...
189.90:211.40 21.50, 20.32 (x158) 11.47 (x156) 8.72 (x37) 7.57 (x27) 0.00 (x0) 1.00 0.29 97
```

Cores 0, 1, 6 and 7 of this profile span 644.3 to 649.7 us; cores 4 and 5, at a clock of 0.79 from x0 to f1, take 665.4 and 661.7. That c1's cores lie closer together is not shown: in another of its executions cores 0 to 3 span 645.2 to 656.1. As a time of the whole chip this run gives no ratio: its median is 685.69 us (678.95 to 695.81), beside 699.17 for the changed kernel (684.19 to 712.46) and 718.51 for the one before. That c1 is faster rests on the stages.

## Why the prediction was right, and where it was not

- **x0's start** (5.0): right. As medians PE starts 6.2 us earlier, 5.5 of it reach the attention, and e4 costs 5.4 at the stage's end.
- **x0's attention** (6.2): too much, 4.7 by the loop's length (5.3 in e3 against e1), at the low end of its 4.5 to 7. The term that was too small is the time after the change, 19.5 us for 20.8: it left out the waits for the last exponentials.
- **x0's tail and f0** (3.0): 0.4 and 3.8, so 4.2. With the two above it makes 14.5 for 14.2, as one term's excess covers another's lack; in r_changed and r_changed_b x0 and f0 gain 12.5 and 13.2. What LEAD 3 does in f0 is not shown.
- **x1** (5.7): too much, 3.7. The second pass and the output did go back to full clock and take 23.9 us for 28.8, 4.9 less. The failed step is that a tile fits into the 3.53 us ahead of the pick: the pick is turned 2.0 to 3.6 us late there, 2.6 in the median, behind a first pass in which the clock fell on every core (90 to 106 us at 0.52 on core 5). On three cores the projection of tile 1 ahead of the norm runs at half clock too, 3.60 us in place of 1.9, and the norm's turn comes 0.8 us later. The prediction named this danger, a late projection that delays the pick, and gave it too little. Its "rule against it" also misreads [rows 4]: neither group of eight records has a wait ahead of it, and PE had worked with no wait from 122.36 us until the clock rose at 130.
- **f1** (0): wrong, a loss of 3.6 us. The step that failed is that three more tiles, 5.2 us of PE by the prediction's own figure, go into the waits for weights. These waits add up to 2.7 us on that core ([rows 5] shows the longest), 2.5 to 3.8 on the eight. I had read one wait and a stage's DMA share (0.71) and not added up the waits. By e5 the three tiles cost 1.7 to 2.1 us of the 3.6, by e2 LEAD 3 costs 1.0, two waits for ACT of 1.6 us together less 0.6 us that it saves ahead of the first turn (1.6 us of waiting for 2.25); the rest, the tile and the sum ahead of the norm among it, was not taken apart.
- **x2** (12.5): right, 13.0, and right in its mechanism: POOL's addition takes 0.72 to 0.73 us (forecast 0.70), and without the running sum the stage is 1.7 to 2.0 us shorter (e6). The half microsecond more comes from the column sums and what stands around them, 1.7 us behind POOL's last addition where the sum had 2.6.
- **f2** (0.8 slower): wrong in sign, 2.2 us faster in the median. By e2 LEAD 3 wins 0.2 to 0.6 us there, where I had it lose; the rest was not taken apart. On two cores f2 is some 2.7 us slower than before: the later buffers that the step names cost a wait for weights, and the clock falls behind it, which no step foresaw.
- **The keys' loop** (0): right within what two profiles of the same kernel differ (194.6 and 196.3 us, before 195.8).
- **The hand-over** (6.0): 4.6 us, and the two reasons given were both off. Two maxima ahead of `row_ready` bring nothing (e8), and the clock brings its 1.3 us in x3 (e7). What is left of the gain, the cast on ACT, the earlier slots and the order of the last parts, was not taken apart. On seven of eight cores PE waits 0.6 to 3.4 us for the sixth slot of keys, the same kind of wait as before. The prediction's own two figures differ here: its sum takes 6.0 us, its list of signs "about 38 us where it took 42.5", which is what came (38.6 for 43.2).
- **x3 and f3** (1.5 slower): f3 1.2 slower, by e2 all of it LEAD 3 (1.8), through later weights as forecast. x3 1.2 us faster, by the identities' clock (e7), a term that stood at nothing.
- **The median**: 664.83 for 662, a gain of 31.0 us for 36.1. Part of the closeness is luck: the forecast was counted from 698.29, the median of three runs, and the comparison of ten gives 695.84; from that the same sum leads to 659.7, 5.1 us too low. Where these 5 us lie is only in part shown. In the two profiles the mean core gained 35.3 us and the slowest 31.4, and by stages the sum agrees with the first profile (35.9) but less with the controls (32.1 and 31.6). The metric is the slowest of eight cores, and in eleven executions of the changed kernel the slowest was one of six different ones and lay 4.8 to 9.9 us above that execution's mean. In the profile of before it lay 2.2 above, but that profile was a lucky one: in four executions of the kernel before beside r_changed it lay 5.3 to 10.2 above, with the cores 9.3 to 18.7 us apart. So it isn't shown that the change made the cores spread wider; what is, is that one profile's slowest core is a poor measure of the slowest in general.

Rival 1, the clock staying where it was, came in part: in x1's first pass, at x2's end and, on two cores, late in f2. e1 puts its price at 4 to 5 us. Rivals 2 and 4 did not come; rival 5's mechanism, a tile that ends late, came in x1, and its like in f1.

## What to carry to other kernels

Work that is moved into an engine's waits is hidden only as far as the waits reach: add up the waits of the loop on several cores and set the sum, and each single wait, against the work and its pieces. Here 6.8 us went into 2.7. A piece put ahead of something that another engine hands over is priced at the clock it will really run at, as it stands in the queue whether it is done or not. Filler matmuls pay where PE itself is the bound right behind the gap, and brought nothing where PE waits for another engine, at a clock of 0.60 as at 0.85. When the metric is the slowest of several cores, look at all the cores and at more than one execution: one profile of the kernel before had its slowest core 2.2 us above the mean, others 5 to 10. That a filler is worth more for the slowest core than for the mean is likely from f2, where it does away with the 27 us, but was not shown for the whole kernel.

## What the runs showed of the hardware

TensorE's clock did not fall at the same places on the eight cores though their programs are the same: late in f2 it fell on two of eight (27 us in place of 22), each time behind a wait for weights of about 1.5 us, and in x1's first pass on all eight in the first profile but on three of eight cores in e7. In the kernel before x1 took 51.8 us on six cores and 52.7 on two, at a clock of 0.69 to 0.75. With identities in the waits (e1) the clock was 1.00 through f2 on all eight cores, and a wait for weights of 1.87 us in f2 cost no more than itself.

POOL's addition of 125 x 256 took 0.72 to 0.73 us with DVE nearly idle (x2) and 0.725 beside a busy DVE (x3): a quarter off for an idle DVE, the lower bound of the prediction, was not there.
